# Criss-cross attention: score products from fp32 to split fp32r, with keys copied across partitions

## What was changed

The queries and keys are split into an fp32r high part and the fp32r residual. Queries keep both parts stacked in 128 partitions (`q_parts`), keys become two tensors of 128 partitions whose lower half is a copy of the upper one, made by two DMAs per unit that ScalarE issues. A product of whole fp32 with 64 channels and 128 columns becomes two accumulating fp32r matmuls with 128 rows of contraction and 256 columns, of which half are used. ScalarE now writes the high parts of q and of k, VectorE the residuals in three operations after it. The score buffer has two double banks in the place of four single ones, and stores are reordered, since keys and queries now need the space of three channel chunks of the previous output.

```diff
--- before.py
+++ after.py
@@ -66,8 +66,8 @@
     BEHIND_V = [("col", 0), ("x", 0), ("col", 1), ("x", 1), ("col", 2), ("col", 3), ("x", 2), ("col", 4), ("col", 5),
                 ("x", 3), ("col", 6)] + [("col", n) for n in range(RING, HALF // 2)] + \
         [("x", 4), ("x", 5), ("x", 6)]
-    STORES = [(0, 0), (1, 0), (1, 1), (1, 2), (1, 3), (0, 1), ("x", 7), (0, 2), (0, 3)] + \
-        [(c, q) for c in (2, 3) for q in range(4)]
+    STORES = [(0, 0), (1, 0), (2, 0), (2, 1), (2, 2), (2, 3), (0, 1), (1, 1), ("x", 7)] + \
+        [(0, 2), (1, 2), (0, 3), (1, 3)] + [(3, q) for q in range(4)]
     POOL_QK = (0, 4, 8, 12)
     AHEAD = 3
     SETS_AT = (24, 28)
@@ -135,7 +135,7 @@
 
         pt_whole, split_hi = shared(("pt_whole", [P, 2, SET, 64], F32), ("split_hi", [P, 2, 2, CH, P], F32R))
 
-        pt_first, queries, v_ring = shared(("pt_first", [P, 2, SET, 64], F32), ("queries", [CQ, PIX], F32),
+        pt_first, q_parts, v_ring = shared(("pt_first", [P, 2, SET, 64], F32), ("q_parts", [P, PIX], F32R),
                                            ("v_ring", [P, RING, 2, CH, 2 * P], F16))
 
         more_hi, s_row = shared(("more_hi", [P, 2, 2, CH, P], F32R), ("s_row", [P, HALF, 64], F32))
@@ -149,11 +149,12 @@
                 nc.sbuf_tensor("wv_t_sb", [P, CH, C], F32) as wv_t_sb, \
                 nc.sbuf_tensor("wv_sb", [P, CH, C], F32) as wv_sb:
             pass
-        xs, v_rows, keys, q_cols = [None] * 2, [None] * 2, [None] * 2, [None] * 2
+        xs, v_rows, k_high, k_low, q_cols = [None] * 2, [None] * 2, [None] * 2, [None] * 2, [None] * 2
         for region in (1, 0):
             m = 1 - region
-            with nc.sbuf_tensor(f"keys{m}", [CQ, PIX], F32) as keys[m], \
-                    nc.sbuf_tensor(f"q_cols{m}", [CQ, HALF, P], F32) as q_cols[m]:
+            with nc.sbuf_tensor(f"k_high{m}", [P, PIX], F32R) as k_high[m], \
+                    nc.sbuf_tensor(f"k_low{m}", [P, PIX], F32R) as k_low[m], \
+                    nc.sbuf_tensor(f"q_cols{m}", [P, HALF, P], F32R) as q_cols[m]:
                 pass
             v_rows[m], xs[region] = shared((f"v_rows{m}", [P, CH, H, 2 * W], F16),
                                            (f"xs{region}", [P, CH, H, W], F32))
@@ -167,7 +168,7 @@
 
         ps = ctx.enter_context(nc.psum_tensor("ps", [P, 8, 512], F32))
         S_BANK, V_BANK, QK_BANK, PT_BANK = 0, 4, 6, 4
-        V_BANKS, S_BANKS = 4, 4
+        V_BANKS = 4
         OUT_BANKS = (0, 1, 2, 3, 6, 7)
         OUTS = len(OUT_BANKS)
 
@@ -183,13 +184,15 @@
         x_loaded = [sem(f"x_loaded{i}") for i in range(UNITS)]
 
 
-        stored = [[sem(f"stored0{q}") for q in range(4)]] + [[sem(f"stored{c}")] * 4 for c in range(1, CH)]
+        stored = [[sem(f"stored{c}{q}") for q in range(4)] for c in range(2)] + \
+            [[sem(f"stored{c}")] * 4 for c in range(2, CH)]
         hi_split = sem("hi_split")
         lo_split = sem("lo_split")
         lo_split_pool = sem("lo_split_pool")
         qk_mm = sem("qk_mm")
-        q_made = sem("q_made")
-        k_made = sem("k_made")
+        qk_hi = sem("qk_hi")
+        qk_lo = sem("qk_lo")
+        k_copied = [sem(f"k_copied{i}") for i in range(UNITS)]
         q_turned = sem("q_turned")
         s_mm = sem("s_mm")
         s_out = sem("s_out")
@@ -252,7 +255,7 @@
 
         def col_keys(t, part):
 
-            return ap(part[:, 2 * t:2 * t + 1], [(W, H), (1, 2)])
+            return ap(part[:, 2 * t:2 * t + 1], [(W, H), (1, 4)])
 
         def unit_pairs(t, b, m, i):
 
@@ -410,9 +413,9 @@
                         image(b + m, m, True)
             image(B - 2, 0, True)
             image(B - 1, 1, False)
-            for q in range(4):
-                sp.wait_ge(stored[0][q], 16 * B + 16)
-            for c in range(1, CH):
+            for c, q in [(c, q) for c in range(2) for q in range(4)]:
+                sp.wait_ge(stored[c][q], 16 * B + 16)
+            for c in range(2, CH):
                 sp.wait_ge(stored[c][0], 64 * B + 16)
 
 
@@ -443,8 +446,7 @@
                     if t >= V_BANKS:
                         pe.wait_ge(v_lo, b * HALF + t - V_BANKS + 1)
                     elif t >= V_BANKS - 2:
-                        pe.wait_ge(q_made, b * UNITS + UNITS - (V_BANKS - 1 - t))
-                        pe.wait_ge(k_made, b * UNITS + UNITS - (V_BANKS - 1 - t))
+                        pe.wait_ge(qk_lo, b * UNITS + UNITS - (V_BANKS - 1 - t))
                     last = products(ps[:, V_BANK + t % V_BANKS, :],
                                     [(hi[:, c], lo[:, c], wv_hi[:, c], wv_lo[:, c]) for c in range(CH)])
                     last.then_inc(v_mm, 1)
@@ -453,8 +455,7 @@
 
                 for s in range(SPLITS):
                     if s % 2 == 0 and s >= 4:
-                        pe.wait_ge(q_made, b * UNITS + s // 2 - 1)
-                        pe.wait_ge(k_made, b * UNITS + s // 2 - 1)
+                        pe.wait_ge(qk_lo, b * UNITS + s // 2 - 1)
                     dst = ps[:, QK_BANK + s // 2 % 2, 256 * (s % 2):256 * (s % 2) + 256]
                     if is_split(s):
                         split_ready(b, s)
@@ -471,20 +472,24 @@
 
                 for n in range(2 * GROUPS):
                     if n < GROUPS:
-                        pe.wait_ge(q_made, b * UNITS + n + 1)
-                        pe.wait_ge(k_made, b * UNITS + n + 1)
+                        pe.wait_ge(qk_lo, b * UNITS + n + 1)
+                        pe.wait_ge(k_copied[n], b * 32 + 32)
                     elif n == GROUPS:
                         pe.wait_ge(q_turned, b * UNITS + UNITS)
-                    if n >= S_BANKS:
-                        pe.wait_ge(s_out, b * 2 * GROUPS + n - S_BANKS + 1)
+                    if n >= 2:
+                        pe.wait_ge(s_out, b * 2 * GROUPS + n - 1)
                     for k in range(4):
                         t = 4 * (n % GROUPS) + k
-                        dst = ps[:, S_BANK + n % S_BANKS, P * k:P * k + P]
+                        dst = ps[:, S_BANK + 2 * (n % 2) + k // 2, 256 * (k % 2):256 * (k % 2) + 256]
+                        pair = t - k % 2
                         if n < GROUPS:
-                            last = pe.matmul(dst, queries[:, P * t:P * t + P], keys[m][:, P * t:P * t + P],
-                                             start=True, stop=True)
+                            queries = q_parts[:, P * t:P * t + P]
+                            keys = [part[:, P * pair:P * pair + 2 * P] for part in (k_high[m], k_low[m])]
                         else:
-                            last = pe.matmul(dst, q_cols[m][:, t], col_keys(t, keys[m]), start=True, stop=True)
+                            queries = q_cols[m][:, t]
+                            keys = [col_keys(pair, part) for part in (k_high[m], k_low[m])]
+                        pe.matmul(dst, queries, keys[0], start=True, stop=False)
+                        last = pe.matmul(dst, queries, keys[1], start=False, stop=True)
                     last.then_inc(s_mm, 1)
 
                 def transposes(g):
@@ -558,6 +563,13 @@
                 act.activation(by_row(slot("hi", s)), x_tiles(m, rows_of(s)), ACT.Copy).then_inc(hi_split, 1)
 
             def image(b, m):
+                def copy_k(i):
+
+                    for part, made in ((k_high[m], qk_hi), (k_low[m], qk_lo)):
+                        act.wait_ge(made, b * UNITS + i + 1)
+                        act.dma_start(unit_pixels(part[0:64], i).bitcast(F32),
+                                      unit_pixels(part[64:128], i).bitcast(F32)).then_inc(k_copied[i], 16)
+
                 for s in range(AHEAD):
                     if is_split(s):
                         split(b, m, s)
@@ -566,21 +578,30 @@
                         if s < SPLITS + 2 and is_split(s):
                             split(b, m, s)
                     act.wait_ge(qk_mm, b * SPLITS + 2 * i + 2)
-                    act.activation(by_parity(queries, i),
-                                   ap(ps[0:CQ, QK_BANK + i % 2, 0:1], [(W, 2 * ROWS), (1, 2), (2, HALF)]),
-                                   ACT.Identity, bias=bqk_sb[0:CQ, :]).then_inc(q_made, 1)
+                    if i % 2 == 0:
+                        act.wait_ge(stored[0][i // 2], b * 16 + 16)
+                    act.activation(by_parity(q_parts[0:64], i),
+                                   ap(ps[0:64, QK_BANK + i % 2, 0:1], [(W, 2 * ROWS), (1, 2), (2, HALF)]),
+                                   ACT.Identity, bias=bqk_sb[0:64, :])
+                    act.activation(unit_pixels(k_high[m][64:128], i), ps[64:128, QK_BANK + i % 2, :],
+                                   ACT.Identity, bias=bqk_sb[64:128, :]).then_inc(qk_hi, 1)
+                    if i:
+                        copy_k(i - 1)
 
                 for n in range(2 * GROUPS):
                     act.wait_ge(s_mm, b * 2 * GROUPS + n + 1)
                     dst = s_row if n < GROUPS else s_col
 
-                    half_step, step = (64, 1) if n < GROUPS else (1, 2)
```

(42 more changed lines are left out.)

## The program it belongs to

```python
q = jnp.einsum('bchw,oc->bohw', x, Wq) + bq[None, :, None, None]
k = jnp.einsum('bchw,oc->bohw', x, Wk) + bk[None, :, None, None]
v = jnp.einsum('bchw,oc->bohw', x, Wv) + bv[None, :, None, None]
e_h = jnp.einsum('bchw,bcgw->bhwg', q, k)          # scores along the column
diag = jnp.eye(h, dtype=bool)[:, None, :]
e_h = jnp.where(diag, NEG_INF, e_h)
e_w = jnp.einsum('bchw,bchu->bhwu', q, k)          # scores along the row
att = jax.nn.softmax(jnp.concatenate([e_h, e_w], axis=3), axis=3)
out_h = jnp.einsum('bcgw,bhwg->bchw', v, att[..., :h])
out_w = jnp.einsum('bchu,bhwu->bchw', v, att[..., h:])
return gamma[0] * (out_h + out_w) + x              # x is (16, 512, 64, 64); q and k have 64 channels
```

## Where the time went without the edit

| | |
|---|---|
| time, median of 3 runs (lowest, highest) | 2984.24 us (2981.42, 2986.2) |
| profiled execution: time, span | 2984.24 us, 2982.4 us |
| busy share: PE, VectorE, ScalarE, GpSimd | 95%, 68%, 58%, 41% |
| granted TensorE clock | 0.992 |
| chain that ended last, by engine | PE 65%, DVE 11%, SPq 9%, DMA 6%, issue 5%, ACT 3% |
| start of two neighbouring units' q evictions on ScalarE | 1152.06 us, 1155.20 us |

### Profiler output for the unedited kernel

How to read it: one execution, slowest core, us unless ns; L and a number is a source line. 1 busy time by engine, 2 the same in 40 slices (tenths; PEclk the granted TensorE clock), 3 DMA queues, 4 the chain that set the end, 5 groups by cost and what they waited for, 6 DMA issues and landing times.

```text
span 2982.4 us, 66043 instructions
## 1 busy us (share of the span) xinstructions
PE 2845.6 (95%) x23552; PEld 2503.8 (84%) x23552; DVE 2032.6 (68%) x2329; ACT 1732.1 (58%) x3091; POOL 1219.4 (41%) x836
## 2 busy tenths in 40 slices
PE   6999999999899999999999999999989999999996
PEld 5788888988888888898888988889788897888886
DVE  4767676776666767578665786756767567676765
ACT  4646657466474665747557465564645646466573
POOL 3334444443443444443344533444334443344442
PEclk9999999999999999999999999999999999999998
DMA  4384564936548366492744937448383483845646
GB/s 145 86 284 127 161 252 97 325 87 209 194 96 308 100 193 218 96 345 68 239 165 98 339 73 246 163 122 304 83 279 123 122 301 86 282 129 163 249 99 240
DMA packets 506182, 544.00 MB, mean 182 GB/s; under 512 B 45536, under 2 KB 439264, under 8 KB 505824
## 3 DMA queue, kind: packets, MB, share of 16 engines
q1 hardware_dynamic: 505824, 539.41, 56.9%
HBM read 270.80 MB, written 268.44 MB: 181 GB/s over the span
## 4 chain that ended last, share of the span: by engine, by line
PE 65%; DVE 11%; SPq 9%; DMA 6%; issue 5%; ACT 3%; POOL 1%; ACTq 0%; POOLq 0%; DVEq 0%
PE ps L428 16%; PE ps L429 16%; PE ps L430 16%; PE ps L467 7%; DVE amax_u L669 7%; DMA v_ring<-v_dram 5%; SPq L390 4%; PE ps L536 3%; PE ps L538 3%; PE ps L537 3%; SPq L366 3%; SPq L350 2%; ACT pt L594 1%; ACT pt_whole L594 1%; DVE xs L771 1%
## 5 line engine op out<-in xcount | busy, mean ns | idle before, releaser
L326 POOL TENSOR_TENSOR split_lo<-xs,split_hi 128x1024 fp32r<-128x1024 f32 x304 | 730.4, 2403 | 1179.2 <-ACT split_hi L558 1171.4
L428 PE MATMUL ps<-wv_hi,split_hi 128*128 128x512 f32 x2048 | 820.5, 401 | 15.2 <-DVE v_rows L721 15.2
L429 PE MATMUL ps<-wv_lo,split_hi 128*128 128x512 f32 x2048 | 814.1, 398 | 0.0
L430 PE MATMUL ps<-wv_hi,split_lo 128*128 128x512 f32 x2048 | 806.6, 394 | 0.0
L721 DVE SCALAR_TENSOR_TENSOR v_rows<-ps,v_mul,v_rows 128x512 f16<-128x512 f32 x512 | 368.5, 745 | 470.4 <-ACT v_rows L604 466.4
L604 ACT ACTIVATE v_rows<-ps,v_mul 128x512 f16<-128x512 f32 x512 | 343.1, 684 | 423.0 <-PE ps L430 351.5
L558 ACT ACTIVATE split_hi<-xs 128x1024 fp32r<-128x1024 f32 x304 | 320.5, 1054 | 309.8 <-PE ps L430 213.6
L428 PEld LDWEIGHTS ps<-wv_hi,split_hi 128*128 128x128 f32 x2048 | 386.4, 189 | 116.9 <-DVE v_rows L721 22.3
L430 PEld LDWEIGHTS ps<-wv_hi,split_lo 128*128 128x128 f32 x2048 | 384.1, 188 | 97.7
L429 PEld LDWEIGHTS ps<-wv_lo,split_hi 128*128 128x128 f32 x2048 | 386.4, 189 | 83.3
L854 POOL TENSOR_TENSOR pt<-pt_whole,pt 64x512 f16<-64x512 f32 x192 | 222.2, 1157 | 470.7 <-ACT pt_whole L594 465.1
(11 more groups left out here) (88 smaller groups left out, 4605.5 us busy)
## 6 DMA issues: line engine op xcount, KB each, us to landing
xs<-x_dram SPq DMA_DIRECT2D x256, 512.0 KB, 8.6
v_dram<-v_rows SPq DMA_DIRECT2D x2048, 64.0 KB, 2.1
v_ring<-v_dram SPq DMA_DIRECT2D x256, 512.0 KB, 9.3
out_dram<-xs SPq DMA_DIRECT2D x256, 512.0 KB, 8.0
wv_t_sb<-wv_t_dram SPq DMA_DIRECT2D x1, 1024.0 KB, 6.1
wv_sb<-wv_dram SPq DMA_DIRECT2D x1, 1024.0 KB, 10.0
wqk_whole<-wqk_t_dram SPq DMA_DIRECT2D x1, 256.0 KB, 2.8
bqk_sb<-bqk_dram SPq DMA_DIRECT2D x1, 0.5 KB, 2.7
```

The lines of the kernel that those rows point to most:

```text
L326: eng.tensor_tensor(by_row(slot("lo", s)), x_tiles(m, rows_of(s)), by_row(slot("hi", s)).bitcast(F32), ALU.subtract).then_inc(lo_split_poo ...
L428: pe.matmul(dst, lh, rh, start=(c == 0), stop=False)
L429: pe.matmul(dst, lh, rl, start=False, stop=False)
L430: last = pe.matmul(dst, ll, rh, start=False, stop=(c == CH - 1))
```

## Measured

Change in run time: +3.7%.

| | before | after |
|---|---|---|
| time, median of four runs | 2982.83 us | 3094.12 us (3089.59 to 3098.98) |
| ratio, 95% interval | | 1.0372, 1.0353 to 1.0392 |
| profiled execution: time, span | 2984.24 us, 2982.4 us | 3104.73 us, 3102.8 us |
| granted TensorE clock | 0.992 | 0.990 |

The account below looks back on a forecast made before the run. TensorE, busy 95% of the span, was taken as the bound, with nothing saved there; 2.3 plus 1.5 plus 0.3, about 4 us for each of 16 images, 65 us, gave 3048 us, range 3005 to 3105 (slower 0.88).

Parts of the forecast that it names:

- two terms: Behind the q/k stage, per image: 1.5 us for VectorE's later start and 0.3 us in the sum, beside scores costing perhaps 0.4.
- the fp32r products save nothing on TensorE: Row and column scores: 32 whole-fp32 products fill 7.41 us, 64 fp32r matmuls 0.12 us apart about 7.6 us; no gain.
- 0.4 us more per image for all scores: Row and column scores on TensorE: together they gain nothing and cost perhaps 0.4 us per image.
- the two-deep buffer: Score stage: the two-deep score buffer gets no term of its own and is charged within the range.
- the q/k units become longer than TensorE's 3.14 us: q/k stage: ScalarE at 3.1 to 3.7 us, VectorE's series about 3.2 us; unit stretches about 0.3 us.
- The term of the sum that was mis-sized: q/k stage: each unit stretches by about 0.3 us, some 2.3 us per image.
- ScalarE would be full with two more DMA issues: q/k unit: a second eviction and two issues of 0.3 to 0.6 us bring ScalarE to 3.1 to 3.7 us.
- the loss behind the last unit is VectorE's later start, 1.5 us: Behind the last q/k unit: VectorE's maxima, gating scale and V tiles, start about 1.5 us later, less a little hidden.
- Later stores of the previous image: Stores of the previous output: no term of their own, charged within the range.

## Review

### Why the prediction was right, and where its sum was short

The prediction said slower, 3048 us within 3005 to 3105; measured were 3094 us, 1.0372 of before. Direction and range held, the range by its width: the forecast loss of 65 us was 111 us. Of the 7.05 us that an image lost, the q/k stage took 4.4, for which the sum had 2.3; the scores and V tiles took 2.7, for which it had 1.8 in two terms.

- **That the fp32r products save nothing on TensorE** held. A whole-fp32 product took 0.23 us, two wide fp32r matmuls take 0.24 us for rows and 0.29 us for columns. But the prediction expected 0.4 us more per image for all scores and put 0.3 into its sum, and they went from 14.5 to 18.4 us. Of the 3.9 us, two causes are shown. The column keys are read in 64 pieces of four elements: with contiguous keys the column stage went from 9.41 to 8.23 us, though the run hardly gained (1.0355), since the V tiles then waited. And the row scores stall in the two-deep buffer behind ScalarE's evictions: 64 matmuls 0.12 us apart fill 7.7 of the 9.03 us, and narrow products with four banks, two changes at once, took 7.28 us. The prediction named the buffer and left it to the range; it did not see the pieces.

- **That the q/k units become longer than TensorE's 3.14 us** held, and this is the main cause of the outcome: the stage went from 30.9 to 35.3 us per image, 4.4 of the 7.05 us that an image lost. The term of the sum that was mis-sized is this stretch, put at 0.3 us in each unit, 2.3 us per image, from ScalarE's load and the series of evictions and residuals alone. With the two causes that follow both taken away, 1.1 us of the stage's loss stay (32.0 us); by the trace that is the series, which was not tried by itself. What was left out is VectorE's early maximum, the 2.29 us reduction over the first eighth of the image that VectorE makes behind the first unit. It stood between two keys operations before, with 0.9 us to spare; with the residuals twice as long and later, it held a q/k bank, and the unit after it took 5.12 us. With it moved ahead of the units, the stage fell by 1.8 us and the ratio to 1.0277.

- **That ScalarE would be full with two more DMA issues** was right in kind: 0.3 to 0.6 us each had been estimated, 0.47 to 2.29 us were measured, and the instructions behind them stood. With the copies issued by SyncE the stage fell by 1.3 us and the ratio to 1.0297, which also frees ScalarE of a wait for VectorE's residual ahead of each second copy; with the maximum moved as well, to 1.0237, so that these two causes carry about 40 of the 111 us (0.0135 of 2983 us). The Trainium skill, "DMA: Bandwidth & Descriptors", section "Issuing engines are not separate DMA queues", says that issuing from several engines saves only the time of the sequencer that starts them, usually small beside the DMA. Here too an issue was small beside its DMA (0.47 and 0.61 us in the median, 4.7 us from issue to landing), and it cost all the same, as it stands on the engine that empties the banks.

- **That the loss behind the last unit is VectorE's later start, 1.5 us** missed the size and half of the cause. The scale by which the V tiles are taken out of PSUM came 2.6 us later behind the first score (22.1 against 19.5 us), but TensorE's scores and first V tiles grew too, from 20.1 to 24.0 us, and the two paths, VectorE's to the scale and TensorE's through the scores, now end within a few tenths of each other: the V tiles, which waited 0.95 us per image for VectorE before, hardly wait (2.4 us in the whole run). Scores and V together lost 2.7 us. That both paths count is shown from both sides. With half the score matmuls left out the scores lost 3.7 us, but TensorE waited 3.1 us per image for the scale, and the kernel was slower (1.0441, against 1.0372), as the granted clock fell to 0.50 around that wait. With three of VectorE's maxima ahead of the units the scale came 4.3 us earlier and nothing was won (1.0299, against 1.0277 with one). With both, three maxima early and half the score matmuls: 1.014. How the 2.7 us divide between the two paths has no answer of its own, since each hides behind the other.

Later stores of the previous image, which the new layout waits for, had also been left to the range. In the trace only GpSimd waits for them, 21 us in the whole run against 14 before; this was not tried by itself.

### What to carry to other kernels

When an eviction in a stage with two banks gets longer, add up all that stands between bank and bank on each engine's stream, including the work that was put there because it was free: it may have had 0.9 us to spare and cost 2 us after. Before a matmul is made cheaper or dearer, look at the second path to the same wait, and at the clock: here shorter scores alone made the kernel slower, and only both paths together paid. The DMA issues cost less here on an engine that nobody waited for at that time.

### What the runs showed of the hardware

- The spacing of the column matmuls went by the pieces of the moving operand, not by its columns: 64 pieces 256 bytes apart cost 0.145 us with 256 columns as with 128, and 256 contiguous columns 0.12 us. The Trainium skill, "SBUF — State Buffer", section "Door 1: The DMA port swizzle", says that consecutive accesses to one 16-byte line run at full bandwidth, given at least two in a line, and that each step to a new line costs. Four fp32r elements are 16 bytes, so by the first of the two the pieces would be free, and contiguous keys step to a new line as often; yet the pieces cost a fifth. The measurement decides.
- A DMA issue of 64 rows of 2 KB on ScalarE's queue took 0.47 us at best, 0.61 us in the median for k_low and 2.29 us at most.
- Less work made TensorE slower. With half the score matmuls left out the granted clock was 0.50 (1.2 of 2.4 GHz) for 3.4 to 6.8 us around the wait for the scale in 14 of 16 images, and V products stood 0.43 instead of 0.23 us apart; with score products of 128 columns it fell from 1.00 to 0.50 in the column scores of every image, and their matmuls stood 0.215 instead of 0.145 us apart. With the wide products it kept 1.00 through scores and V tiles. Ahead of the fall TensorE had waited on the evictions, or had run the narrow matmuls without a wait.
